# Attention steps 1 to 5 reordered on TensorE: keys, values, sums and weighted values between the bursts of scores

**Profile.** The page is one execution under the profiler, slowest core; times in us unless marked ns, Lnnn a source line. Parts: engine busy times, 40 slices in busy tenths (PEclk is TensorE's granted clock), DMA queues, the critical chain, the costliest instruction groups (busy, mean ns, idle before and its releaser), DMA issues.

```text
span 376.1 us, 5851 instructions
## 1 busy us (share of the span) xinstructions
PE 368.0 (98%) x2304; PEld 179.8 (48%) x2304; DVE 270.1 (72%) x460; ACT 165.0 (44%) x241; POOL 60.3 (16%) x58
## 2 busy tenths in 40 slices
PE   8999999999999999999999999999999999999996
PEld 2655446353635354453434456565444444544442
DVE  2474445689897979888977388889979788879310
ACT  1421253364645455462706636366643454535100
POOL 1230200222314050505102101000000000035200
PEclk9999999999999999999999999999999999999999
DMA  8978499420202020000000000000000000000101
GB/s 267 232 219 179 115 199 207 127 82 1 84 2 82 2 84 1 3 2 1 2 1 3 0 3 1 0 2 0 0 3 0 0 2 1 2 28 29 58 29 56
DMA packets 9159, 19.78 MB, mean 53 GB/s; under 512 B 1791, under 2 KB 4735, under 8 KB 9003
## 3 DMA queue, kind: packets, MB, share of 16 engines
q1 hardware_dynamic: 5556, 13.01, 10.8%
q0 software_dynamic: 3152, 6.29, 9.3%
q10 hardware_dynamic: 423, 0.10, 0.1%
HBM read 23.78 MB, written 1.84 MB: 68 GB/s over the span
## 4 chain that ended last, share of the span: by engine, by line
PE 93%; DVE 2%; ACT 2%; DMA 1%; SPq 1%; issue 0%
PE pair L1083 26%; PE pair L1113 13%; PE pair L814 7%; PE pair L879 7%; PE pair L827 6%; PE pair L807 6%; PE pair L858 6%; PE pair L800 5%; PE pair L866 5%; PE pair L839 3%; PE pair L873 3%; PE pair L823 3%; DVE row_max L564 2%; ACT e_sb L402 2%; PE pair L835 2%; DMA wv_sb<-wv 1%
## 5 line engine op out<-in xcount | busy, mean ns | idle before, releaser
L1083 PE MATMUL pair<-x2t,w_sb 128*128 128x384 f16 (+1 forms) x512 | 99.5, 352 | 0.0
L564 DVE TENSOR_REDUCE row_max<-pair 112x2 f32<-112x750 f32 x64 | 57.7, 934 | 23.1 <-PE pair L827 23.1
L1083 PEld LDWEIGHTS pair<-x2t,w_sb 128*128 128x128 bf16 x512 | 50.0, 98 | 47.8 <-issue 1.6
L402 ACT ACTIVATE e_sb<-pair 125x896 f32<-125x896 f32 x48 | 42.2, 917 | 17.1 <-PE pair L839 16.7
L827 PE MATMUL pair<-k_sb,q_all 32*112 32x375 f32 x256 | 33.5, 473 | 0.0
L478 ACT ACTIVATE ffn_f<-pair 128x384 f32<-128x384 f32 (+1 forms) x32 | 17.2, 539 | 29.8 <-PE pair L1083 29.7
L313 POOL TENSOR_TENSOR w_hat<-w_hat,w_sb 128x1024 bf16<-128x1024 bf16 x6 | 12.7, 2122 | 88.9 <-DVE row_max L564 88.9
L814 PE MATMUL pair<-xo_t,wqo 128*128 128x448 f32 x64 | 25.7, 547 | 0.9 <-DVE xo_t L556 0.9
L586 DVE RECIPROCAL rec<-pair 128x448 f32<-128x448 f32 x8 | 23.6, 2949 | 3.6 <-PE pair L866 3.6
L407 ACT ACTIVATE w2abs<-w_sb 128x1024 bf16<-128x1024 bf16 x24 | 25.3, 1056 | 0.6 <-DVE w_hat L600 0.6
L879 PE MATMUL pair<-wqo,xo_t 128*128 128x512 f32 x56 | 25.5, 598 | 0.0
(11 more groups left out here) (122 smaller groups left out, 509.0 us busy)
## 6 DMA issues: line engine op xcount, KB each, us to landing
ctx_sb<-ctx_t SPq DMA_DIRECT2D x7, 750.0 KB, 4.1
w_sb<-w_gu POOLq DMA_DIRECT2D x4, 1024.0 KB, 11.1
w_sb<-w_proj POOLq DMA_DIRECT2D x1, 2048.0 KB, 24.2
x_sb<-x SPq DMA_DIRECT2D x7, 256.0 KB, 5.5
out<-wqo SPq DMA_DIRECT2D x7, 256.0 KB, 2.0
wqo<-wq SPq DMA_DIRECT2D x2, 512.0 KB, 7.5
wqo<-wo SPq DMA_DIRECT2D x1, 1024.0 KB, 7.3
ctx_sb<-ctx_t SPq DMA_DIRECT2D x4, 187.5 KB, 4.1
```

The lines of the kernel that those rows point to most:

```text
L402: act.activation(e_v[:, c, 2 * p:2 * p + 2, :], pair[at][0:KC, :, 0:RS], ACT.Exp).then_inc(exp_done, 1)
L564: dve.tensor_reduce(row_max[:, 2 * p:2 * p + 2, r], pair[at][0:S, :, 0:NKEY], AX_X, ALU.max) \
L1083: last = pe.matmul(bank[to][:, 0:cols], w_gu_v[:, j, c, col:col + P], x2t[:, part, c, at:at + cols], start=(c == 0 and part == 0), stop=(c ...
```

**Old kernel.**

| | before |
|---|---|
| median of 3 runs | 378.37 us |
| the profiled execution's own time | 377.95 us |
| its span | 376.1 us |
| PE (TensorE matmul) busy | 368.0 us, 98% |
| DVE (VectorE) busy | 270.1 us, 72% |
| ACT (ScalarE) busy | 165.0 us, 44% |
| POOL (GpSimd) busy | 60.3 us, 16% |

**Task.**

```python
def reference(x, ctx, mask, Wq, Wk, Wv, Wo, w_gate_up, w_proj):
    # x (8, 112, 512), ctx (8, 375, 512): 16 query heads in 4 groups of keys and values, head size 32
    x = x + attention(layernorm(x), ctx, ctx, mask, Wq, Wk, Wv, Wo)
    x = x + ffn(layernorm(x), w_gate_up, w_proj)
    return x

def attention(query, key, value, mask, Wq, Wk, Wv, Wo):
    ...
    scores = einsum('bqghd,bkgd->bghqk', Q / sqrt(32), K) + slope * (k - q)
    w = softmax(where(mask, scores, lowest), axis=-1)
    return einsum('bghqk,bkgd->bqghd', w, V).reshape(b, q_len, 512) @ Wo

def ffn(x, w_gate_up, w_proj):
    gate, up = split(x @ ternary_quant(w_gate_up).T, 2, axis=-1)     # groups of 64 weights
    return rms_norm(silu(gate) * up) @ ternary_quant(w_proj).T
```

**Modification.** In steps 1 to 5 the weighted values of a batch's last third move ahead of the first row scores, keys stand between the first and second row scores, and the three sets of sums of batch b - 1 move from steps b - 1 and b into step b, one behind each of the next three pairs of scores. The reciprocal of batch b - 1 is made in two halves, one late in step b and one early in step b + 1; weighing (GpSimd) and half of the quantization's rest (VectorE) come a step later too. Values go to bank 4 instead of 5. The semaphore `pvc_done` becomes `pv_done` and `sums_done`. Steps 0 and 6 run the same code with their own branches.

```diff
@@ -302,7 +302,7 @@
 
             def weigh(b):
                 pool.wait_ge(pv_copied, b + 1)
-                pool.wait_ge(rec_done, b + 1)
+                pool.wait_ge(rec_done, 2 * (b + 1))
                 o = o_t[:, :, b * S:(b + 1) * S]
                 pool.tensor_tensor(o, o, rec[:, :].rearrange("p (r n) -> p r n", r=R), ALU.mult).then_inc(o_done, 1)
 
...
@@ -320,9 +320,10 @@
 
 
             for b in range(1, B - 1):
-                pool.wait_ge(mx_read, row_pairs(b + 1, 1, 0))
+                if b > 1:
+                    weigh(b - 2)
                 quantize_rest(2 * b - 1)
-                weigh(b - 1)
+            weigh(B - 3)
             for t in range(3):
                 invert_deviation(t)
             weigh(B - 2)
...
@@ -398,7 +399,7 @@
             def exp(b, c, p, at):
                 act.wait_ge(sc_done, score_pairs(b, c, p))
                 if b and p == 0:
-                    act.wait_ge(pvc_done, 3 * (b - 1) + c + 1)
+                    act.wait_ge(sums_done, 3 * (b - 1) + c + 1)
                 act.activation(e_v[:, c, 2 * p:2 * p + 2, :], pair[at][0:KC, :, 0:RS], ACT.Exp).then_inc(exp_done, 1)
 
             def double_abs(n):
...
@@ -414,7 +415,7 @@
                     .then_inc(mean_copied, 1)
 
             def copy_sums(b):
-                act.wait_ge(pvc_done, 3 * (b + 1))
+                act.wait_ge(pv_done, b + 1)
                 act.activation(o_t[:, :, b * S:(b + 1) * S], bank[PV][:, 0:RS].rearrange("p (r n) -> p r n", r=R),
                                ACT.Copy).then_inc(pv_copied, 1)
 
...
@@ -442,7 +443,7 @@
                 if b == 0:
                     copy_queries(6)
                 if b + 2 < B:
-                    copy_values(b + 2, 5 if b else 4)
+                    copy_values(b + 2, 4)
                 copy_means(2 * b + 1, B01)
                 if b == 0:
                     copy_queries(7)
...
@@ -579,11 +580,13 @@
                     dve.wait_ge(max_in[(b - 1) % 2], max_uses(b - 1))
                 dve.tensor_copy(max_sb[:, :], bank[at][0:MROWS, 0:S // 2].bitcast(BF16)).then_inc(max_copied, 1)
 
-            def invert(b):
-                dve.wait_ge(pvc_done, 3 * (b + 1))
+            def invert(b, *halves):
+                dve.wait_ge(sums_done, 3 * (b + 1))
                 if b:
                     dve.wait_ge(o_done, b)
-                dve.reciprocal(rec[:, :], bank[DEN][:, 0:RS]).then_inc(rec_done, 1)
+                for k in halves:
+                    cols = slice(k * RS // 2, (k + 1) * RS // 2)
+                    dve.reciprocal(rec[:, cols], bank[DEN][:, cols]).then_inc(rec_done, 1)
 
             def quantize_signs(n):
                 k, w = n % 2, w_sb[:, n * NCH:(n + 1) * NCH]
...
@@ -653,29 +656,36 @@
 
             def step(b):
                 maxima(b + 1, 1, B01, B23)
-                maxima(b + 1, 2, B67, B01)
+                if b > 1:
+                    invert(b - 2, 1)
+                maxima(b + 1, 2, B01, B67)
                 if b:
-                    invert(b - 1)
+                    quantize_rest(2 * b - 2)
+                if b == B - 2:
+                    add_attention(0)
                 maxima(b + 1, 3, B67, B23)
                 split_max(b + 1)
                 if b == B - 2:
-                    add_attention(0)
+                    invert(b - 1, 0, 1)
+                elif b:
+                    invert(b - 1, 0)
                 quantize_signs(2 * b)
                 quantize_value(2 * b)
                 if b == B - 2:
                     add_attention(1)
                 quantize_signs(2 * b + 1)
-                quantize_value(2 * b + 1)
                 if b + 2 < B:
                     maxima(b + 2, 0, B01, B23)
-                quantize_rest(2 * b)
+                quantize_value(2 * b + 1)
+                if b == B - 2:
+                    quantize_rest(2 * b)
                 copy_max(b + 1, 7)
 
             for b in range(B - 1):
                 step(b)
             add_attention(2)
             normalise(0)
-            invert(B - 2)
+            invert(B - 2, 0, 1)
             normalise(1)
             add_attention(3)
             x2_low(0)
...
@@ -685,7 +695,7 @@
             normalise(3)
             add_attention(4)
             x2_low(2)
-            invert(B - 1)
+            invert(B - 1, 0, 1)
 
             def hidden(n):
                 half, j = n // KH, n % KH
...
@@ -855,17 +865,19 @@
                         pe.wait_ge(q_copied, 2 * R)
                 for g in range(G):
                     to = slice(g * DH, (g + 1) * DH)
-                    pe.matmul(bank[PV][to, 0:RS], v_sb[0:KC, b % 3, c, to], e_v[:, c, g, :],
-                              start=(c == 0), stop=(c == NC - 1))
+                    last = pe.matmul(bank[PV][to, 0:RS], v_sb[0:KC, b % 3, c, to], e_v[:, c, g, :],
+                                     start=(c == 0), stop=(c == NC - 1))
+                if c == NC - 1:
+                    last.then_inc(pv_done, 1)
 
             def weight_sums(b, c):
                 if c == 0 and b:
-                    pe.wait_ge(rec_done, b)
+                    pe.wait_ge(rec_done, 2 * b)
                 for g in range(G):
                     to = slice(g * DH, (g + 1) * DH)
                     last = pe.matmul(bank[DEN][to, 0:RS], ones[0:KC, 0:DH], e_v[:, c, g, :],
                                      start=(c == 0), stop=(c == NC - 1))
-                last.then_inc(pvc_done, 1)
+                last.then_inc(sums_done, 1)
 
             def group_means(n, at):
                 pe.wait_ge(abs_done, n + 1)
...
@@ -951,39 +963,44 @@
 
             def step(b):
                 more, nxt = b + 2 < B, b + 1
+                if b:
+                    pe.wait_ge(exp_done, score_pairs(b - 1, 2, 1))
+                    weighted_values(b - 1, 2)
                 pe.wait_ge(mx_read, row_pairs(nxt, 0, 0))
                 row_scores(nxt, 1, 0, B01)
                 pe.wait_ge(mx_read, row_pairs(nxt, 0, 1))
                 row_scores(nxt, 1, 1, B23)
-                if b:
-                    pe.wait_ge(exp_done, score_pairs(b - 1, 2, 1))
-                    weighted_values(b - 1, 2)
-                    weight_sums(b - 1, 2)
-                    pe.wait_ge(max_copied, b + 1)
-                else:
+                if b == 0:
                     pe.wait_ge(max_copied, 1)
                     queries(5)
-                row_scores(nxt, 2, 0, B67)
-                pe.wait_ge(mx_read, row_pairs(nxt, 1, 0))
-                row_scores(nxt, 2, 1, B01)
-
-                if b:
+                    pe.wait_ge(q_copied, 5)
+                else:
                     pe.wait_ge(pv_copied, b)
-                else:
-                    pe.wait_ge(q_copied, 5)
                 if more:
                     keys(b + 2, 4)
                 else:
                     pe.wait_ge(wo_in, 16)
                     out_projection(0)
+                pe.wait_ge(mx_read, row_pairs(nxt, 1, 0))
+                row_scores(nxt, 2, 0, B01)
+                pe.wait_ge(max_copied, b + 1)
+                row_scores(nxt, 2, 1, B67)
+                if b:
+                    weight_sums(b - 1, 0)
+
                 pe.wait_ge(mx_read, row_pairs(nxt, 1, 1))
                 pe.wait_ge(max_in[b % 2], max_uses(b))
                 key_scores(b, 0, 0, B23)
+                pe.wait_ge(mx_read, row_pairs(nxt, 2, 0))
+                key_scores(b, 0, 1, B01)
+                if b:
+                    weight_sums(b - 1, 1)
                 pe.wait_ge(mx_read, row_pairs(nxt, 2, 1))
-                key_scores(b, 0, 1, B01)
                 row_scores(nxt, 3, 0, B67)
                 pe.wait_ge(exp_done, score_pairs(b, 0, 0))
                 row_scores(nxt, 3, 1, B23)
+                if b:
+                    weight_sums(b - 1, 2)
                 pe.wait_ge(exp_done, score_pairs(b, 0, 1))
                 key_scores(b, 1, 0, B01)
                 pe.wait_ge(mx_read, row_pairs(nxt, 3, 0))
...
@@ -991,15 +1008,14 @@
 
                 pe.wait_ge(mx_read, row_pairs(nxt, 3, 1))
                 group_means(2 * b, B23)
-                if b:
-                    pe.wait_ge(rec_done, b)
-                else:
+                if b == 0:
                     pe.wait_ge(q_copied, 6)
                     queries(6)
-                    pe.wait_ge(k_copied, 3)
                 if more:
-                    values(b + 2, 5 if b else 4)
+                    pe.wait_ge(k_copied, b + 3)
+                    values(b + 2, 4)
                 else:
+                    pe.wait_ge(rec_done, 2 * b)
                     out_projection(1)
                 pe.wait_ge(exp_done, score_pairs(b, 1, 0))
                 group_means(2 * b + 1, B01)
...
@@ -1011,21 +1027,21 @@
                 pe.wait_ge(exp_done, score_pairs(b, 1, 1))
                 key_scores(b, 2, 1, B67)
                 if more:
-                    pe.wait_ge(k_copied, b + 3)
                     pe.wait_ge(v_copied, b + 3)
```

(25 more changed lines are left out.)

**Outcome.** Run time went up by 2.3%.

The changed kernel takes 386.89 us (median of 4 runs, 386.45 to 387.68) against 378.49 us before (4 runs): a ratio of 1.0232, 95% interval 1.0208 to 1.0256. It is slower by 8.4 us; the prediction was 377.6.

A forecast was written before the change was run, and what follows sets the result against it. TensorE was taken to bound steps 1 to 5, busy 19.39 of 19.68 us. Minus 3.5, plus 2.6, plus 0.6 made about 0.3 us less, shaded to 377.6 us; range 374.0 to 380.8 us.

The forecast's parts named there:

- Denser bursts of scores: Steps 1 to 5: score bursts gain 1.05 us, sums pay back 0.3; net 0.7 us a step, minus 3.5 in all.
- The sums: Steps 1 to 5: three blocks of 1.65 us become 1.65 and four of 0.9, costing 0.3 us more a step.
- the estimated 1.1: Steps 1 to 5: each key-score pair estimated at about 1.1 us, 0.94 stretched by 448/375 columns.
- VectorE, with 2.7 us to spare in a step, should just keep up: Steps 1 to 5: VectorE, busy 16.99 us of a 19.68 us step, should just keep up with the denser matmuls.
- The strongest way to slower: Half reciprocal between maxima delays each pair; every burst waits half a microsecond, the gain is gone: 382 us.
- Step 6 costs 2.6 us net: Step 6: about 2.9 us idle TensorE, some 0.5 for the attention addition, less the step's own gain: plus 2.6 us.
- The wait for the reciprocal: Step 6: second output projection waits for batch 5's whole reciprocal after the last maxima, about 2.9 us of idle TensorE.
- Step 0 costs 0.6 us: Step 0: no sums to fill gaps, and keys no longer separate row scores from key scores: plus 0.6 us.
- another half microsecond: Steps 0 and 6: counted waits may overlap, so the sum of about 0.3 us less is shaded to 377.6 us.

**Why the prediction was wrong.**

The measured time is 386.9 us, 8.4 us or 2.3% slower than before; forecast were 377.6 us and no change to speak of. The main cause lies in step 6, where TensorE waits 3.3 us for a reciprocal and then runs a projection at a lower clock; in the trace that is 5.3 us more from the group means ahead of the projection to those behind it. A collision of GpSimd with VectorE in the steps before is nearly as large, 4.4 us, and it is the largest part of what the prediction missed, since 2.6 us for step 6 were forecast. With the projection sent to another bank, so that it needs no reciprocal, the changed kernel took 381.4 us; with GpSimd's passes moved earlier, 382.0; with both, 376.7, against 377.75 for the kernel before on the same chip.

- **Denser bursts of scores gain 0.7 us in each of five steps.** Right in kind, mis-sized. Without the collision a step took 19.27 us instead of 19.68, a gain of 0.41. The sums cost 0.3 as forecast, but the pairs of key scores took 1.3 us, not the estimated 1.1: the second half of a pair waits for maxima that VectorE has only just begun (0.61 us for bias matmuls that take 0.42 unhindered).
- **VectorE, with 2.7 us to spare in a step, should just keep up.** This failed. The spare time was read from VectorE's busy time over a whole step and not from what runs beside it. GpSimd's two passes over the feed-forward weights used to start upon a row maximum early in the step; now they follow VectorE's own share of the rest, in the middle of the step, so that the second pass runs when VectorE negates the maxima; that instruction went from 0.17 to 1.78 us and ended within 0.03 us of the pass. It sits ahead of the half reciprocal, the signs and the next step's maxima, and the next step's row scores lost 0.9 us. Steps 2 to 5 thus grew by 0.48 us each instead of shrinking by 0.7. With the passes earlier the negation took 0.175 us again, which shows that the pass was the reason. The strongest way to slower that the prediction named was another one: a half reciprocal between the maxima would make every burst wait half a microsecond. With GpSimd's passes moved and that half reciprocal still in its place, the wait at the head of the steps was gone, so it was not the reason.
- **Step 6 costs 2.6 us net.** The wait for the reciprocal was seen, at 2.9 us, and was 3.3. That the size is so near is in part luck: with GpSimd's passes moved earlier the wait was 2.45 us, and the other 0.86 came from the collision, which held the negation ahead of the reciprocal for 1.03 us. What the wait brings was not seen: the projection behind it took 5.40 us instead of 3.60, at a mean granted clock of 0.67. With the wait gone, the same projection took 3.60 us at full clock. Net of the sums that moved into it, step 6 grew by 6.3 us: 5.3 between its two group means (9.15 us instead of 3.88), 0.9 at its head by the collision, and the rest ahead of the first group means.
- **Step 0 costs 0.6 us.** Measured 0.7, net of the sums that moved out of it; no run was made to show its reason.

In sum: 5.3 us in step 6, 0.9 at each head of steps 2 to 6, 0.7 in step 0 and 0.15 left in step 6 (it took 25.68 us with both changes, 1.5 of them moved sums, against 24.03), less 0.4 in each of five steps, make 8.6 us; the span grew by 8.5. The prediction had added up to 0.3 us less: of the 8.8 us between, 4.4 are the collision, 2.8 step 6 beyond the 2.6 forecast, and 1.5 the part of the gain that did not come. It then took off another half microsecond, as waits in steps 0 and 6 might overlap; both steps cost more than forecast instead.

On the collision, the Trainium skill ("SBUF — State Buffer", section "SBUF: two separate sides") says that VectorE and GpSimd share a pair of ports, which a GpSimd instruction, or a VectorE instruction of the kinds that need the pair, holds to its end while the other blocks. The trace agrees: the negation ended with the pass, 142.70 against 142.67 us, and instructions that read PSUM beside a pass kept their time (1.79 us for two maxima, 1.55 for a half reciprocal). On the clock, the Trainium skill ("TensorE: Matmul & The Clock Gate", section "Part 1: The HAM clock gate") says that the engine's clock is gated by how busy it has been; the trace agrees with 0.67 behind the wait and 1.00 without it.

Whether another layout of step 6, say a half reciprocal ahead of its maxima, would do as well as the changed bank was not tried.

**What to carry to other kernels.**

When a reorder moves a GpSimd pass, ask which VectorE instructions now run beside it: a tiny instruction on the path to the next maxima can be held for the whole pass, here 1.6 us, and an engine's spare time does not show it. Look for the last step, where the new order meets other work, and price a TensorE wait with the slower matmuls behind it, here 1.8 us on top of 3.3 in the trace. Undo such side effects one at a time before judging the order itself: it was worth 0.4 us a step.

**What the hardware showed that was not expected.**

A wait of TensorE was followed by slow matmuls for longer in one execution than in another, and the shorter wait had the longer slow stretch. In the trace of the changed kernel, 3.31 us of waiting for the reciprocal of step 6 were followed by a projection of 5.40 us at a mean granted clock of 0.67; in that of the kernel with GpSimd's passes moved earlier, 2.45 us of waiting by one of 6.55 us at 0.55. From the start of the group means ahead of the projection to those behind it that is 9.15 and 9.21 us, against 3.65 without the wait: 5.5 us either way. In the second case the mean clock was already 0.81 in the window of the wait, and 0.55 over the projection, near one half, says that most of it ran at 1.2 GHz, the lower of the two levels, before the clock rose to 2.4 GHz again.

This is one traced execution of each kernel, and it does not show that a shorter wait costs as much. Over the whole span the mean granted clock was 0.996 in the one trace and 0.991 in the other, and the four timed executions of either kernel have both values, two of each. So how long the clock stays low differs between executions of one kernel, and what decides it stays open. With the wait taken away it was 0.999 or 1.000 in all four.
